# Two transformer blocks: the rotary attention stages with their input, q/k and v work one step further ahead, and new orders on all engines

## The diff under test

- Rotary stages: q/k items are made 3 items ahead, not 2 (`lead`); v, the transposed input and its parts one step earlier (`fore`). The prologue makes the additional items.
- One semaphore for each of the four rotary sums of an item, in place of one for all.
- In rotary steps VectorE makes the sum of Q2, and the copies of T0 and V1; it copies O0 and ScalarE O1 (before: the reverse).
- Fill order: rotary V0 behind O1; plain TURN ahead of OUT. The lists of all engines are reordered.

```diff
@@ -23,8 +23,8 @@
...
-PLAIN_FILLS = ("T0", "T1", "Q0", "Q1", "T2", "T3", "V0", "Q2", "O0", "O1", "Q3", "V1", "OUT", "TURN")
-ROTARY_FILLS = ("T0", "T1", "Q0", "T2", "T3", "V0", "Q1", "Q2", "O0", "O1", "Q3", "V1", "TURN", "OUT")
+PLAIN_FILLS = ("T0", "T1", "Q0", "Q1", "T2", "T3", "V0", "Q2", "O0", "O1", "Q3", "V1", "TURN", "OUT")
+ROTARY_FILLS = ("T0", "T1", "Q0", "T2", "T3", "Q1", "Q2", "O0", "O1", "V0", "Q3", "V1", "TURN", "OUT")
...
-        qk_ready, v_ready, rot_done = sem("qk_ready"), sem("v_ready"), sem("rot_done")
+        qk_ready, v_ready = sem("qk_ready"), sem("v_ready")
+        rot_done = [sem(f"rot_done{i}") for i in range(QK)]
...
+                st["lead"], st["fore"] = (3, 1) if st["rot"] else (2, 0)
...
-                return off(st, b, 0) and (v_copied[i], b + (k0 + 1))
+                return off(st, b, st["fore"]) and (v_copied[i], b + (k0 + 1 + st["fore"]))
             if name in ("Q0", "Q1", "Q2", "Q3"):
-                return (not isinstance(b, int) or off(st, b, 2 - b % 2)) and (qk_copied[i], b + (k0 + 3))
-            return off(st, b, SLOTS) and (h_ready, b + (s0 + SLOTS + 1))
+                return (not isinstance(b, int) or items(st, b, b % SLOTS)) and (qk_copied[i], b + (k0 + st["lead"] + 1))
+            return off(st, b, SLOTS + st["fore"]) and (h_ready, b + (s0 + SLOTS + st["fore"] + 1))
...
+
+        def items(st, b, slot):
+
+            half = (slot + st["lead"]) % 2
+            pair = off(st, b, st["lead"] - half)
+            return pair and (pair[0], st, b + st["lead"], half, (slot + st["lead"] - half) % SLOTS)
...
-                    pair = off(st, b, 2 - slot % 2)
-                    if pair:
-                        rotated(pair[0], st, b + 2, slot % 2, (slot + 2 - slot % 2) % SLOTS, i)
+                    made = items(st, b, slot)
+                    if made:
+                        rotated(*made, i)
...
@@ -481,14 +491,13 @@
                     now = (st, b, slot)
                     before = earlier(*now, 1)
                     if before:
-                        norm(*before, 1)
-                        bias(*before)
+                        sums(*before, 3)
+                    sums(*now, 0)
                     spread(*now)
-                    sums(*now, 0)
+                    bias(*now)
                     sums(*now, 1)
                     norm(*now, 0)
-                    sums(*now, 2)
-                    sums(*now, 3)
+                    norm(*now, 1)
                     lower(*now)
 
                 over(pool, rotary_step if st["rot"] else plain_step)
@@ -561,17 +570,17 @@
...
@@ -660,18 +674,16 @@
 
                 def rotary_step(b, slot):
                     now = (st, b, slot)
-                    turned(*now, 0)
                     turned(*now, 1)
                     exp(*now, 0)
                     turned(*now, 2)
                     turned(*now, 3)
+                    exp(*now, 1)
+                    attended(*now, 1)
                     values(*now, 0)
-                    exp(*now, 1)
-                    attended(*now, 0)
                     exp(*now, 2)
                     exp(*now, 3)
                     feed(*now)
-                    values(*now, 1)
 
                 over(act, rotary_step if st["rot"] else plain_step)
                 run_out(st, rotary_step if st["rot"] else plain_step)
@@ -835,7 +847,8 @@
...
+            def copy_v(st, b, par, half, src_bank):
+                nk, kfirst = st["nk"], st["kfirst"]
+                dve.wait_ge(v_ready, b * 2 + (kfirst * 2 + half + 1))
+                wait(dve, o_ready, b * 2 + (kfirst - 1) * 2)
+                dve.tensor_copy(v[0:nk, par, BANK * half:BANK * (half + 1)],
+                                bank[src_bank][0:nk, :]).then_inc(v_copied[half], 1)
...
-                wait(dve, rot_done, e * QK + (st["rfirst"] * QK + i - 1))
+                wait(dve, rot_done[(i + 2) % QK], e + (st["rfirst"] + i // 2))
...
+            def rotated(pst, st, e, half, slot, i):
+
+                n = N if i < 2 else pst["nk"]
+                tile = TPB * half + 2 * (i % 2)
+                dve.wait_ge(qk_copied[i], e + (st["kfirst"] + 1))
+                mul = rot_mul[i % 2][:, :, :, :, 0:n]
+                dve.tensor_tensor((qT if i < 2 else kT)[:, tile:tile + 2, slot:slot + 2, 0:n],
+                                  mul[:, :, 0, :, :], mul[:, :, 1, :, :], ALU.add).then_inc(rot_done[i], 1)
...
@@ -956,8 +997,8 @@
                     keys(*now, 0)
                     peaks(*now, 1)
                     turned(*now, 2)
+                    turned(*now, 3)
                     peaks(*now, 2)
-                    turned(*now, 3)
                     center(*now)
                     keys(*now, 2)
                     attended(*now, 0)
@@ -970,18 +1011,21 @@
                     before = earlier(*now, 1)
                     if before:
                         inverse(*before, 1)
+                    turned(*now, 0)
                     finish(*now)
                     peaks(*now, 0)
                     peaks(*now, 1)
                     products(*now, 0)
                     peaks(*now, 2)
+                    products(*now, 1)
+                    products(*now, 2)
+                    attended(*now, 0)
+                    center(*now)
+                    sums(*now, 2)
+                    inverse(*now, 0)
                     peaks(*now, 3)
-                    center(*now)
-                    products(*now, 1)
-                    inverse(*now, 0)
-                    products(*now, 2)
-                    attended(*now, 1)
                     products(*now, 3)
+                    values(*now, 1)
 
                 over(dve, rotary_step if st["rot"] else plain_step)
...
-                pe.wait_ge(rot_done, b * QK + (st["rfirst"] + 2 - slot % 2) * QK)
+                for i in range(QK):
+                    pe.wait_ge(rot_done[i], b + (st["rfirst"] + 2 - slot % 2))
...
-                        if not half:
-                            pe.wait_ge(parts_ready, st["kfirst"] + 2)
-                            pe.wait_ge(h_ready, st["first"] + SLOTS)
+                    pe.wait_ge(h_ready, st["first"] + SLOTS)
+                    for e in range(st["lead"]):
+                        if e % 2 == 0:
+                            pe.wait_ge(parts_ready, st["kfirst"] + e + 2)
                         for i in range(QK):
-                            if half:
-                                pe.wait_ge(qk_copied[i], st["kfirst"] + 1)
-                            project_qk(st, half, 0, i, 4 + i)
+                            if e:
+                                pe.wait_ge(qk_copied[i], st["kfirst"] + e)
+                            project_qk(st, e % 2, e - e % 2, i, 4 + i)
+                    if st["fore"]:
+                        for half in range(2):
+                            pe.wait_ge(qk_copied[half], st["kfirst"] + st["lead"])
+                            project_v(st, 0, 4 + half, 0, half)
+                        pe.wait_ge(qk_copied[2], st["kfirst"] + st["lead"])
+                        turn(st, SLOTS, 0, 6)
                     for i in range(QK):
-                        pe.wait_ge(qk_copied[i], st["kfirst"] + 2)
+                        pe.wait_ge(qk_copied[i], st["kfirst"] + st["lead"])
...
@@ -1210,9 +1266,9 @@
                 def plain_step(b, slot):
                     now = (st, b, slot)
                     turned(*now, 0)
+                    turned(*now, 1)
                     scored(*now, 0)
                     scored(*now, 1)
-                    turned(*now, 1)
                     qk(*now, 0)
                     qk(*now, 1)
                     turned(*now, 2)
@@ -1223,26 +1279,26 @@
                     attended(*now, 1)
                     qk(*now, 3)
                     values(*now, 1)
+                    feed(*now)
                     finish(*now)
-                    feed(*now)
 
                 def rotary_step(b, slot):
                     now = (st, b, slot)
                     turned(*now, 0)
                     scored(*now, 0)
-                    scored(*now, 1)
                     turned(*now, 1)
                     qk(*now, 0)
                     turned(*now, 2)
                     turned(*now, 3)
-                    values(*now, 0)
                     qk(*now, 1)
                     qk(*now, 2)
                     attended(*now, 0)
                     attended(*now, 1)
+                    values(*now, 0)
                     qk(*now, 3)
                     values(*now, 1)
                     feed(*now)
+                    scored(*now, 1)
                     finish(*now)
```

More of the change, by code:

```diff
@@ L433, in attention @@
                     if st["rot"]:
-                        for half in range(2):
+                        for e in range(st["lead"]):
                             for i in range(QK):
-                                rotated(st, st, half, half, 0, i)
+                                rotated(st, st, e, e % 2, e - e % 2, i)
```

(102 more changed lines are left out.)

3 lines of the change are left out of this document (2 added, 1 removed).

## What the kernel has to compute

```python
# block 0 (16 heads of 64), float32
h = _ada_ln(x, t, n1_w, n1_b);  x = _attn(h, h, q1, k1, v1, o1_w, o1_b, H) + x
h = _ada_ln(x, t, n2_w, n2_b);  x = _attn(h, context, q2, k2, v2, o2_w, o2_b, H) + x
h = _ada_ln(x, t, n3_w, n3_b);  x = _ff(h, ff_w1, ff_b1, ff_w2, ff_b2) + x
# block 1, its attention:
q = _rope(_heads(xq @ wq), sq, cq)
k = _rope(_heads(ctx @ wk), sk, ck)
sim = jnp.einsum('bhnd,bhmd->bhnm', q, k) * DH ** (-0.5)
a = jax.nn.softmax(sim, axis=-1)
o = jnp.einsum('bhnm,bhmd->bhnd', a, v)
x = o.transpose(0, 2, 1, 3).reshape(...) @ wo + bo + x
# _rope: re = xe * c - xo * s;  ro = xe * s + xo * c
```

## The kernel as it stood

| what | before |
|---|---|
| time, median of 3 runs | 3574.27 us (3573.22 to 3574.57) |
| the profiled execution's own time | 3574.56 us |
| its span | 3572.8 us |
| TensorE matmul (PE) busy | 3467.6 us, 97% |
| TensorE weight load (PEld) busy | 3194.4 us, 89% |
| VectorE (DVE) busy | 2591.2 us, 73% |
| ScalarE (ACT) busy | 2783.7 us, 78% |
| GpSimd (POOL) busy | 2126.3 us, 60% |
| mean granted TensorE clock | 0.997 |

### Its profile

The page is one execution under the profiler, slowest core; times in us unless marked ns, Lnnn a source line. Parts: engine busy times, 40 slices in busy tenths (PEclk is TensorE's granted clock), DMA queues, the critical chain, the costliest instruction groups (busy, mean ns, idle before and its releaser), DMA issues. The chain is left out here.

```text
span 3572.8 us, 119419 instructions
## 1 busy us (share of the span) xinstructions
PE 3467.6 (97%) x39445; PEld 3194.4 (89%) x39445; DVE 2591.2 (73%) x6880; ACT 2783.7 (78%) x11281; POOL 2126.3 (60%) x2247
## 2 busy tenths in 40 slices
PE   7999999999999999999989999999999999999989
PEld 6999999999999999989978888888888888888889
DVE  6777777786666666677777777777777777777742
ACT  6888888888888888875567777777788888888867
POOL 3444444444444444443377777777777777777732
PEclk9999999999999999999999999999999999999999
DMA  6000000000000000000000000000000000000001
GB/s 144 0 0 0 0 0 0 0 18 2 0 0 0 0 0 0 0 24 0 17 2 0 0 0 0 0 0 0 1 2 0 0 0 0 0 0 0 1 15 33
DMA packets 33096, 23.16 MB, mean 6 GB/s; under 512 B 13087, under 2 KB 29535, under 8 KB 32991
## 3 DMA queue, kind: packets, MB, share of 16 engines
q1 hardware_dynamic: 32991, 21.81, 2.4%
HBM read 17.61 MB, written 4.19 MB: 6 GB/s over the span
## 5 line engine op out<-in xcount | busy, mean ns | idle before, releaser
L578 ACT ACTIVATE probs<-bank,neg_max 128x128 f32<-128x128 f32 (+1 forms) x4096 | 1438.2, 380 | 111.2 <-DVE neg_max L823 106.4
L404 POOL TENSOR_TENSOR probs<-probs,inv_sum 128x1024 f32<-128x1024 f32 (+1 forms) x512 | 943.7, 1843 | 766.7 <-DVE inv_sum L830 766.7
L578 ACT ACTIVATION_READ_ACCUMULATOR probs<-bank,neg_max 128x1 f32 x4096 | 914.3, 223 | 0.0
L823 DVE TENSOR_REDUCE neg_max<-bank 128x4 f32<-128x512 f32 (+1 forms) x1024 | 654.7, 660 | 192.0 <-PE bank L1096 178.3
L863 DVE TENSOR_TENSOR rot_mul<-bank,turns 128x512 f32<-128x512 f32 (+1 forms) x1024 | 647.7, 673 | 16.4 <-PE bank L1054 4.4
L587 ACT ACTIVATE probsT<-bank 120x512 f32<-120x512 f32 (+1 forms) x640 | 372.8, 611 | 309.7 <-PE bank L1106 309.4
L1106 PE MATMUL bank<-ident,probs 128*128 128x128 f32 (+1 forms) x4096 | 587.7, 276 | 6.0 <-POOL probs L404 3.5
L422 POOL TENSOR_TENSOR qT<-rot_mul 128x512 f32<-128x512 f32 x256 | 329.2, 1286 | 345.4 <-DVE rot_mul L863 345.3
L1119 PE MATMUL bank<-probsT,v 128*64 128x128 f32 (+1 forms) x8192 | 505.4, 276 | 4.8 <-ACT probsT L587 4.2
L1129 PEld LDWEIGHTS bank<-w_o,oT 128*128 128x128 f32 x4096 | 487.1, 192 | 20.4 <-DVE oT L844 2.5
L1129 PE MATMUL bank<-w_o,oT 128*128 128x128 f32 x4096 | 499.4, 275 | 1.8 <-DVE oT L844 0.9
(11 more groups left out here) (111 smaller groups left out, 6858.5 us busy)
## 6 DMA issues: line engine op xcount, KB each, us to landing
out<-x_all SPq DMA_DIRECT2D x64, 64.0 KB, 1.6
ctx_all<-in_ctx SPq DMA_DIRECT2D x1, 2880.0 KB, 33.0
rot_mul<-in_L_xcond_q SPq DMA_DIRECT2D x2, 512.0 KB, 5.4
w_o<-in_L_xcond_o_w SPq DMA_DIRECT2D x2, 512.0 KB, 12.6
rot_mul<-in_L_xcond_sa_wkv SPq DMA_DIRECT2D x2, 512.0 KB, 4.0
w<-in_L_xcond_ff_w SPq DMA_DIRECT2D x3, 256.0 KB, 4.1
rot_mul<-in_L_xcond_ca_wkv SPq DMA_DIRECT2D x2, 384.0 KB, 4.5
x_all<-in_x SPq DMA_DIRECT2D x1, 512.0 KB, 4.5
```

The source lines that it names most:

```text
L404: pool.tensor_tensor(pg, pg, r, ALU.mult).then_inc(p_ready, 1)
L578: last = act.activation(probs[:, c_, k, 0:nk], bank[c_][:, k * nk:(k + 1) * nk], ACT.Exp, bias=neg_max[:, par, h:h + 1], accum_out=row_sum ...
L823: dve.tensor_reduce(neg_max[:, par, HC * c_:HC * c_ + HC], bank[c_][:, 0:HC * st["nk"]].rearrange("p (h j) -> p h j", h=HC), AX_X, ALU.max ...
```

## Measured

The kernel needs nearly the same time, 0.3% less.

The kernel takes 3564.28 us (median of 9 runs, 3557.78 to 3567.26) against 3573.81 us before (9 runs, 3573.03 to 3574.57): a ratio of 0.997, 95% interval 0.9961 to 0.9979. It is faster by 9.5 us, where 48 us were forecast.

What follows compares the result with a forecast made beforehand. TensorE was taken to set the pace; rotary steps of 12.4 us save 0.35 + 0.38 us, times 64, 47 us, with plain stages staying within some us: 3526 us, 8 times in 10 between 3490 and 3566 us.

Steps and rivals of the forecast that it cites:

- The wait of the scores for the last key sum: Rotary steps: every second step the scores wait for GpSimd's last key sum; claimed to go, 0.43 us a step.
- The wait of the q/k product Q1 for the bank of Q0: Rotary steps: Q1's fill waits for VectorE's products of Q0 to empty its bank; claimed to go, 0.33 us a step.
- A ring through VectorE: Rotary steps: VectorE's work from T0's copy to Q3's products loops with TensorE's next T0; load 11.8 us, step 12.4 us.
- ScalarE and GpSimd get lighter and follow: Rotary steps: both engines have less work and were expected not to hold up the step; no size given.
- The plain stages are at 99 to 100% TensorE busy and stay within some us: Plain self and cross stages: TensorE already full, so their time was claimed to change by only some us.
- The bound of 72 us: Rotary stages: largest saving, down to the plain steps, 0.67 and 0.46 us, 64 steps each, together 72 us.

## Looking back

### Why the prediction was wrong

The main cause: the change took away the waits that it was meant to take, but in the rotary steps it made TensorE wait, ahead of the attention products, for ScalarE's copies of two quarters of the transposed probabilities (T2 and T3), which stand behind four exponentials. With these copies moved ahead of the exponentials, and nothing else, the kernel took 3529.58 us instead of 3564.28. The forecast was 3526.

- *The wait of the scores for the last key sum, 0.43 us a step, goes.* It did: the time from the first record of T0, the first quarter of the transposed probabilities, to the scores fell from 0.970 to 0.530 us (rotary self) and from 0.925 to 0.530 us (cross), 53 us over the 128 rotary steps. This is where the gain comes from.
- *The wait of the q/k product Q1 for the bank of Q0, 0.33 us a step, goes.* It went, but it was mis-sized. It was idle time of the weight load, and most of it was hidden behind matrix products still running. With the new wait for the copies taken out, the q/k and v products and T2 and T3 of a self step take 5.45 us together against 5.60 us before: some 0.15 us.
- *A ring through VectorE keeps the rotary step at 12.4 us; ScalarE and GpSimd get lighter and follow.* This is the step that failed. VectorE came to 90% busy (11.3 us a step, where 11.8 were estimated), but it did not set the step: with the same list on VectorE the copies' move brought the self step from 12.53 to 12.24 us, and with one sum moved back to GpSimd, which left VectorE busy for 561.57 us of 600 instead of 541.24, the step stayed at 12.53 us. ScalarE had less to do and did not follow in time: its list puts two copies that TensorE needs behind 1.4 us of exponentials. This was so before the change, and the copies come hardly later (they end 2.49 us behind the start of T2, before 2.46 us). But the v product V0, which took 0.84 us of TensorE's time between T3 and Q1, was moved behind the attention, and the attention, which began 3.25 us behind the start of T2, is now due before the copies are done. The prediction counted that move for the wait that it ends, and nothing for the time that V0 had covered. That cost 28 us of the profiled execution.
- *The plain stages are at 99 to 100% TensorE busy and stay within some us.* They lost 8.2 us (823.8 and 774.9 us, before 819.3 and 771.2), though TensorE was as busy as before; with their old orders alone put back the kernel took 3555.33 us. The term was left out of the sum. The plain cross step was also misread: 12.32 us came from a window that reaches past the end of the stage, and the step was 12.18 us. The bound of 72 us worked out from it would have been 82 us; the forecast itself does not use it.
- *Not in the forecast at all:* in most runs the mean granted clock is 0.994 to 0.996, and the median lies 6.5 us above the profiled execution (0.997). Where a trace of a kernel with the same steps shows such a clock, the lower level holds for about 27 us at the end of the rotary cross stage instead of 10 us; for the changed kernel itself this is inferred. And GpSimd's lower parts of the input, now behind its second normalization, hold up the first q/k product by 0.06 us (self) and 0.13 us (cross) a step, up to 12 us in all. That is not a gain to be had by the order alone: with these parts put ahead of the normalization the kernel took 3791.18 us.

With the wait for the copies and the plain orders both undone the kernel takes 3523.34 us. That this is near the forecast is in part luck: the forecast had 12.4 us for both rotary steps and nothing for the plain ones, and with the copies moved the rotary steps take 12.24 and 12.43 us.

### What to carry to other kernels

An engine that gets less work can still become the one that is waited for: follow each result that the bounding engine needs through the list of the engine that makes it, and see what stands ahead of it there, when a filler such as the v product V0 is moved away. Price a wait where the bounding engine's own products stop, from the starts of consecutive groups, not from idle weight loads. And where an engine shows 100% busy, count what it gets through: a new order of the same products cost 0.06 us a step in the plain self stage, where no wait of its products shows.

### What the runs showed of the hardware

Small operations of VectorE can last as long as GpSimd's work beside them. With one rotary sum moved back to GpSimd, the input's normalization on VectorE (128x128) took 1365 ns instead of 336, where GpSimd's sum began with it. With GpSimd's lower parts of the input put ahead of its normalization, an addition on VectorE of two elements a partition, with both inputs in SBUF, took 3067 ns on average in the cross stage instead of 408; in the step looked at it lasted 3.10 us, up to the end of two GpSimd operations in a row (1.79 and 1.20 us). The Trainium skill, "SBUF — State Buffer", section "Who interferes with whom", says that VectorE and GpSimd share a pair of ports that one of them holds for a whole instruction, and that a VectorE instruction with two SBUF inputs contends for it. The addition's times agree (3.10 us), though the ports themselves do not show in a trace.

The granted clock of one and the same kernel, the changed one, differed from run to run (0.994 to 0.998), and its time with it (3567.3 to 3557.8 us). In the trace at 0.997 the clock falls at the end of the rotary cross stage: 0.83 granted in 20 us of which TensorE is busy for 14.52. It is at 1.00 again from 3440 to 3460 us, with TensorE busy for all of the 20 us. The Trainium skill, "TensorE: Matmul & The Clock Gate", section "What's actually happening", says that the lower clock is the resting state and activity lifts it; the fall to 0.83 and the return to 1.00 agree.
